# Count groups 0 and 1 stored plainly, two count tiles summed on VectorE, and a reordered start and one copying engine in the third network's attention

## The edit

Three groups of edits.

*Counts.* Groups 0 and 1 are stored with plain indirect DMAs, without adding. After all groups have landed, ACT loads tiles 0 and 1 of `cnt_tab` at once, SP loads the same two tiles of `cnt_odd` into `LCO` (in the space of `PT`), and DVE adds them. POOL sums tiles 2 to 9 first, and 0 and 1 last, once the loads are done.

*Start of the third attention.* `CWS` moves to the bottom of the working space, so `SPLIT_WORDS` falls to 1416: the early bias load takes 8584 words, but waits for the split (`cws_ready`); the late one takes 1416. The load of tile 1 waits for the second tile's queries (`q_in1`). In `STACK_ORDER` the moves (0, 1) and (1, 2) change places, and POOL copies the second tile's queries ahead of the last two key moves. For the first tile ACT splits these queries at head 4 in place of 2, DVE at 5 in place of 3.

*Copy in the third attention.* ACT copies all 1250 turned columns; DVE's copy and the waits for `t_out_d` go.

```diff
+SUM_ORDER = [*range(2, NT), 0, 1]
-STACK_ORDER = [(1, 0), (1, 1), (0, 0), (1, 2), (0, 1), (0, 2)]
+STACK_ORDER = [(1, 0), (1, 1), (0, 0), (0, 1), (1, 2), (0, 2)]
...
+        LCO = view(aPT, P, 2, N)
...
+        CWS = [view(r + k * D, SK, D).bitcast(BF16) for k in (1, 0)]
+        SPLIT_WORDS = r + D - aR; r += 2 * D
         CWR = view(r, SK, 2 * D); r += 2 * D
         CWH, CWM = [view(r + k * D, SK, D).bitcast(BF16) for k in range(2)]; r += 2 * D
-        CWS = [view(r + k * D, SK, D).bitcast(BF16) for k in range(2)]; r += 2 * D
-        SPLIT_WORDS = r - aR
...
+                if L == 0:
+                    wait(sp, S["grp_done"], t("grp_done"))
+                    for k in range(2):
+                        sp.wait_ge(S[f"counted{k}"], 16 * EC // 2)
+                    for i in range(2):
+                        load_tile(sp, LCO[:, i, :], odd_rows[i], f"lct_in{i}")
...
+            wait(sp, S["cws_ready"], at("qkv2")("cws_ready"))
             load_tile(sp, BIA[1].rearrange("p d h -> p (d h)")[:, SPLIT_WORDS:], bia_rows[0][:, SPLIT_WORDS:], "bia_first")
...
+                if i == 1:
+                    sp.wait_ge(S["q_in1"], 64)
...
-                                          in_=NGRP[:, k:k + 1], in_offset=None, bounds_check=N * N + E - 1, oob_is_err=True,
-                                          compute_op=ALU.add).then_inc(S[f"counted{g % 2}"], 16)
+                    if g < 2:
+                        o = gp.indirect_dma_start(out=table, out_offset=where, in_=NGRP[:, k:k + 1], in_offset=None,
+                                                  bounds_check=N * N + E - 1, oob_is_err=False)
+                    else:
+                        o = gp.indirect_dma_start(out=table, out_offset=where, in_=NGRP[:, k:k + 1], in_offset=None,
+                                                  bounds_check=N * N + E - 1, oob_is_err=True, compute_op=ALU.add)
...
-            for i in range(NT):
-                if i >= 2:
-                    gp.wait_ge(S[f"cnt_sum{i % 2}"], 16 * (i // 2))
+            for n, i in enumerate(SUM_ORDER):
+                if n >= 2:
+                    gp.wait_ge(S[f"cnt_sum{i % 2}"], 16 * (n // 2))
+                if i < 2:
+                    gp.wait_ge(S[f"lct_in{i}"], 64)
...
             double_queries(0)
             move_keys(3)
-            move_keys(4)
-            gp.wait_ge(S["k_moved1"], 16 * KC * 3)
             gp.wait_ge(S["k_moved0"], 16 * KC * 2)
             double_queries(1)
+            move_keys(4)
             move_keys(5)
...
+                    if i < 2:
+                        step(v.tensor_tensor(c, c, LCO[:, i, :], ALU.add))
...
-                    if 1 <= n <= steps:
+                    if 1 <= n <= steps and not third:
                         take_blocks(n - 1)
...
-                    if third and n % heads == 3 and n < steps - heads:
+                    if third and n % heads == (3 if n >= heads else 5) and n < steps - heads:
...
-                act.wait_ge(S[f"cnt_sum{i % 2}"], 16 * (i // 2 + 1))
-                if i >= 2:
+                if i < 2:
+                    for k in range(2):
+                        act.wait_ge(S[f"counted{k}"], 16 * EC // 2)
+                else:
+                    act.wait_ge(S[f"cnt_sum{i % 2}"], 16 * (i // 2))
...
-                        act.activation(pairs(PT[:, m % 2, :])[:, 2:5, :], halves(m % 2)[:, 2:5, :], ACT.Copy).then_inc(S["t_out_a"], 1)
+                        mine = slice(0 if heads == BH else 2, 5)
+                        act.activation(pairs(PT[:, m % 2, :])[:, mine, :], halves(m % 2)[:, mine, :], ACT.Copy).then_inc(S["t_out_a"], 1)
...
-                        if heads == BH and h == 2 and i + 1 < NT:
+                        if heads == BH and h == (2 if i else 4) and i + 1 < NT:
```

More of the change, by code:

```diff
@@ L271, in att_stage @@
             n = heads * NT
-            stage(name, s_done=n, max_ready=n, negmax=n, p_ready=n, t_done=n, t_out_a=n, t_out_d=n, pv_done=n,
+            stage(name, s_done=n, max_ready=n, negmax=n, p_ready=n, t_done=n, t_out_a=n, t_out_d=n if heads < BH else 0, pv_done=n,
                   o_ready=NT, oT_done=NT, oT_out=NT, **more)
@@ L281, in build @@
             logs = dict(lc_pre=NT, lc_log=NT, lc_ready=NT, lc_saved0=8 * NT, lc_saved1=8 * NT) if L == 0 else {}
-            att_stage(f"att.{L}", 4, w3_in=16, hi_ready=1, w_ready=1, oT_hi=NT, lct_in0=16 * NT, lct_in1=16 * NT, **logs)
+            att_stage(f"att.{L}", 4, w3_in=16, hi_ready=1, w_ready=1, oT_hi=NT, lct_in0=16 * NT + (0 if L else 32), lct_in1=16 * NT + (0 if L else 32), **logs)
             stage(f"wo.{L}", w4_in=16, w5_in=16, hi_ready=2, w_ready=1, upd_done=NT, x_upd=NT)
@@ L419, in _ @@
                 if L == LAYERS - 1:
+                    for k in range(2):
+                        sp.wait_ge(S[f"cnt_sum{k}"], 16 * NT // 2)
                     load_counts(0)
@@ L545, in _ @@
                 for k in range(G * g, G * g + G):
-                    gp.indirect_dma_start(out=(cnt_odd if g % 2 else cnt_tab)[:, :], out_offset=bass.IndirectOffsetOnAxis(ap=WIDX[:, k:k + 1].bitcast(U32), axis=0),
-                                          in_=NGRP[:, k:k + 1], in_offset=None, bounds_check=N * N + E - 1, oob_is_err=True,
-                                          compute_op=ALU.add).then_inc(S[f"counted{g % 2}"], 16)
+                    table, where = (cnt_odd if g % 2 else cnt_tab)[:, :], bass.IndirectOffsetOnAxis(ap=WIDX[:, k:k + 1].bitcast(U32), axis=0)
+                    if g < 2:
[4 more added lines that the diff above has]
+                                                  bounds_check=N * N + E - 1, oob_is_err=True, compute_op=ALU.add)
+                    o.then_inc(S[f"counted{g % 2}"], 16)
             for k in range(2):
                 gp.wait_ge(S[f"counted{k}"], 16 * EC // 2)
-            for i in range(NT):
-                if i >= 2:
-                    gp.wait_ge(S[f"cnt_sum{i % 2}"], 16 * (i // 2))
+            for n, i in enumerate(SUM_ORDER):
[3 more added lines that the diff above has]
+                    gp.wait_ge(S[f"lct_in{i}"], 64)
                 gp.dma_start(cnt_rows[i], odd_rows[i], accum_op=ALU.add, max_dma_last_dim=4 * N).then_inc(S[f"cnt_sum{i % 2}"], 16)
@@ L1017, in log_counts @@
                 if part == 0:
-                    wait(v, S[f"lct_in{i % 2}"], t(f"lct_in{i % 2}"), 32 * (i // 2 + 1))
+                    wait(v, S[f"lct_in{i % 2}"], t(f"lct_in{i % 2}"), 32 * (i // 2 + 2))
+                    if i < 2:
+                        step(v.tensor_tensor(c, c, LCO[:, i, :], ALU.add))
                     v.tensor_scalar(c, c, float(2.0 ** -60), 0.0, ALU.max, ALU.add, accum_out=DEG[:, i:i + 1]).then_inc(S["lc_pre"], 1)
@@ L1811, in scores @@
                         wait(pe, S["t_out_a"], t("t_out_a"), n - 1)
-                        wait(pe, S["t_out_d"], t("t_out_d"), n - 1)
+                        if split_at is not None:
+                            wait(pe, S["t_out_d"], t("t_out_d"), n - 1)
                     if split_at is not None:
@@ L1849, in product @@
                     wait(pe, S["t_out_a"], t("t_out_a"), n + 1)
-                    wait(pe, S["t_out_d"], t("t_out_d"), n + 1)
+                    if split_at is not None:
+                        wait(pe, S["t_out_d"], t("t_out_d"), n + 1)
                     if h == 0 and i >= 2:
```

## What the kernel has to compute

```python
def _sparse_attention(x, src, dst, wq, bq, wk, bk, wv, bv, wo, bo):
    q = (x @ wq + bq).reshape(N, H, Dh) * Dh ** (-0.5)
    k = (x @ wk + bk).reshape(N, H, Dh)
    v = (x @ wv + bv).reshape(N, H, Dh)
    scores = jnp.einsum('ehd,ehd->eh', q[src], k[dst])
    smax = jax.ops.segment_max(scores, src, num_segments=N)
    ex = jnp.exp(scores - smax[src])
    denom = jax.ops.segment_sum(ex, src, num_segments=N)
    attn = ex / denom[src]
    out = jax.ops.segment_sum(attn[:, :, None] * v[dst], src, num_segments=N)
    return out.reshape(N, D) @ wo + bo
...
def _L2_gnn_ref(x, edge_index, att_bias, ...):
    z = _layernorm(x, ln_att_g, ln_att_b)
    ...
    s = jnp.einsum('ehd,ehd->eh', q[src], k[dst]) / np.sqrt(D) + att_bias
    m = jax.ops.segment_max(s, src, num_segments=n)
    p = jnp.exp(s - m[src])
    ...
edge_index = jnp.stack([src, dst])
h = jnp.maximum(_layernorm(x, axis=-1), 0.0)
x = x + _L0_gnn_ref(h, edge_index, node_vec1, ...)
h = jnp.maximum(_layernorm(x, axis=-1), 0.0)
x = x + _L1_gnn_ref(h, ..., edge_index)
h = jnp.maximum(_layernorm(x, axis=-1), 0.0)
x = x + _L2_gnn_ref(h, edge_index, edge_attr_8, ...)
h = jnp.maximum(_layernorm(x, axis=-1), 0.0)
x = x + _L3_gnn_ref(h, edge_index, ...)
```

## Where the time went without the edit

| | us |
|---|---|
| median of 3 runs (3182.21 to 3183.76) | 3183.55 |
| the profiled execution | 3188.36 |
| its span in the profile | 3186.5 |
| PE busy in the span | 2842.1 (89%) |
| DVE busy | 1712.8 (54%) |
| ACT busy | 1122.3 (35%) |
| POOL busy | 819.4 (26%) |

### Its profile

One profiled execution on the slowest core, in us unless ns is written; L12 is line 12 of the kernel. 1 busy time (PEld: TensorE's weight loads), 2 busy tenths in 40 slices (PEclk: granted clock), 3 DMA queues, 4 the chain that ended last, 5 costly groups with the idle time before them and its releaser, 6 DMA issues.

```text
span 3186.5 us, 41655 instructions
## 1 busy us (share of the span) xinstructions
PE 2842.1 (89%) x16876; PEld 2332.2 (73%) x16876; DVE 1712.8 (54%) x3312; ACT 1122.3 (35%) x1646; POOL 819.4 (26%) x596
## 2 busy tenths in 40 slices
PE   2787719999999999999999999999999699999998
PEld 2676519987889877899778997664548588886754
DVE  7896216667455475555654555524054477775332
ACT  0013216644355442454423554302023344443310
POOL 4888851012224420144120442110001100000000
PEclk9999959999999999999999999999999799998999
DMA  7432259761011111111110112520022665643130
GB/s 231 73 67 34 21 90 319 266 235 47 5 45 35 37 28 36 36 34 26 47 36 28 34 27 71 138 64 13 19 93 69 140 144 141 142 105 111 35 94 32
DMA packets 132765, 258.64 MB, mean 81 GB/s; under 512 B 82853, under 2 KB 85334, under 8 KB 126848
## 3 DMA queue, kind: packets, MB, share of 16 engines
q1 hardware_dynamic: 31905, 157.49, 17.9%
q0 software_dynamic: 94592, 72.52, 11.1%
q10 hardware_dynamic: 6078, 25.97, 2.2%
HBM read 163.39 MB, written 90.15 MB: 80 GB/s over the span
## 4 chain that ended last, share of the span: by engine, by line
PE 69%; DVE 13%; POOL 7%; issue 6%; DMA 3%; ACT 3%; ACTq 0%; POOLq 0%; DVEq 0%; SPq 0%
PE banks L1855 11%; PE banks L1755 8%; PE banks L1844 6%; PE banks L1931 5%; DVE arena L1060 4%; PE banks L1764 4%; PE banks L1766 3%; PE banks L1765 3%; PE banks L1774 3%; PE banks L1775 3%; PE banks L1776 3%; POOL cnt_odd L546 3%; PE banks L1822 2%; PE banks L1824 2%; PE banks L1823 2%
## 5 line engine op out<-in xcount | busy, mean ns | idle before, releaser
L1855 PE MATMUL banks<-arena 125*125 125x128 f32 (+1 forms) x4800 | 565.0, 274 | 0.0
L1855 PEld LDWEIGHTS banks<-arena 125*125 125x125 f32 x4800 | 549.2, 190 | 0.0
L1060 DVE CUSTOM_DVE_ANT_0 arena<-banks,arena 125x1250 f32<-125x1250 f32 x240 | 427.5, 1781 | 5.0 <-issue 4.7
L1844 PE MATMUL banks<-arena 125*125 125x125 f32 x2400 | 312.4, 279 | 120.8 <-ACT arena L1610 120.5
L571 POOL DMA_INDIRECT bia_tab<-arena x160 | 199.0, 1244 | 835.3 <-DVE arena L1034 792.7
L1844 PEld LDWEIGHTS banks<-arena 125*125 125x125 f32 x2400 | 290.6, 194 | 124.9 <-ACT arena L1610 124.9
L1603 ACT ACTIVATE arena<-banks 125x750 f32<-125x750 f32 x240 | 190.9, 795 | 507.8 <-PE banks L1844 503.8
L1610 ACT ACTIVATE arena<-arena 125x1250 f32<-125x1250 f32 x240 | 320.9, 1337 | 81.7 <-DVE arena L1063 81.2
L1755 PE MATMUL banks<-arena 128*125 128x512 f32 (+1 forms) x640 | 268.6, 571 | 5.7 <-DVE arena L967 3.2
L566 POOL DMA_INDIRECT arena<-bia_tab,arena x160 | 201.3, 1258 | 138.1 <-DMA bia_tab<-arena 95.4
L1968 PE MATMUL banks<-arena 125*125 125x25 bf16 (+1 forms) x1280 | 154.8, 262 | 88.7 <-DVE arena L1134 88.2
(11 more groups left out here) (275 smaller groups left out, 5204.7 us busy)
## 6 DMA issues: line engine op xcount, KB each, us to landing
bia_tab<-arena POOLq DMA_DIRECT2D x9, 5000.0 KB, 62.8
arena<-bia_tab SPq DMA_DIRECT2D x9, 4375.0 KB
arena<-in_w SPq DMA_DIRECT2D x32, 1024.0 KB, 5.0
arena<-lc_tab SPq DMA_DIRECT2D x30, 546.9 KB
arena<-key_dram SPq DMA_DIRECT2D x19, 500.0 KB, 4.1
cnt_tab<-arena ACTq DMA_DIRECT2D x1, 6187.5 KB, 28.1
cnt_odd<-arena ACTq DMA_DIRECT2D x1, 6187.5 KB, 42.4
cnt_tab<-cnt_odd POOLq DMA_DIRECT2D x10, 610.4 KB, 8.9
```

The lines of the kernel that those rows point to most:

```text
L1060: v.tensor_tensor_reduce(out=pairs(PR[:, n % 2, :]), in0=halves(n % 2), in1=add, scale=1.0, scalar=-3.0e38, op0=ALU.add, op1=ALU.max, accu ...
L1844: o = pe.transpose(hv[:, j // 2, (j % 2) * P:(j % 2 + 1) * P], PR[:, n % 2, j * P:(j + 1) * P], IDENT[0:P, 0:P])
L1855: o = pe.matmul(bank(6 + i % 2)[:, h * dh:(h + 1) * dh], PT[:, n % 2, j * P:(j + 1) * P], V[:, j, h * dh:(h + 1) * dh], start=(j == 0), st ...
```

## Timing with the edit

Change in run time: -1.7%.

The changed kernel takes 3130.39 us, the median of four runs (3128.65 to 3131.83); the kernel before, run beside it, 3183.66. The ratio is 0.9831, with a 95% interval of 0.9814 to 0.9848. The profiled execution took 3130.12 us, its span is 3128.2 us. The forecast was 3130.

What follows compares the result with a forecast made beforehand. PE was taken as full except at the start, before layer 0 and in a dent at 2470 to 2550 us. 3188.36 - 12 - 18 - 24 = 3134.4 us profiled, 4.8 us lower as median: 3130 us; range 3112 to 3148.

Steps and rivals of the forecast that it cites:

- Stores: Counts on POOL: plain stores let group 2 start at 84.5 us in place of 94.29, gaining 9.8 us.
- Two tiles on DVE: Between last count and layer 0's first maximum: loads and DVE additions replace the first sums, gaining 2 us.
- 11 to 17 us: Table loads after the last count: time forecast from their start, with twice the bytes and a larger share.
- the loss of 2.2 us: Table loads before layer 0: result if SP's two added loads are paid in full on the shared engines.
- Start of the third attention: Third attention's first steps: stall 14.2 us gone, first maximum 2 us earlier, slow clock 2 us; 18 us gained.
- Part 1: Counts up to layer 0: plain stores and the two tiles added on DVE together gain 12 us.
- The rival of the stuck keys: Third attention's start: key move ends with tile 1's bias, step 0 starts 18 us late; 3147 us, chance 0.12.
- One engine copies: Third attention's steady steps: ACT copies all columns, eight steps take 37.1 us against 39.47; 24 us gained.
- ACT becomes the bound: Third attention's steps: copy, exponential and turn in sequence set the pace; 3195 us at 2.8 us copy, chance 0.03.
- 4.70 us a step: Third attention: another wait adds 0.2 us between scores and exponential, halving the copy's gain; 3142 us, chance 0.10.
- Part 3: Third attention's steady steps: copying by ACT alone gains 24 us, bounds 0 and 32 us.
- The sum: Whole kernel: gains of 12, 18 and 24 us give 3134.4 us profiled, 4.8 us less for the median: 3130 us.

Runs made afterwards that it cites:

- the two variants: Changed kernel with POOL's sums held until the table loads landed, 3139.08 us; changed kernel with SP's table loads behind its weights, 3141.26 us.
- Part 3 undone: Changed kernel with DVE copying two of five blocks again and PE waiting for both copies: 3166.59 us, ratio 0.9886.

## Afterwards

### Why the prediction was right or wrong, step by step

*Stores.* Right in size on the recorded pair of traces (9.5 of 9.8 us), by another sum; in the group of the run that undid it 4.7 to 8.2 us. Group 2 started at 86.82 us, not 84.5: the zeros released group 1 at 68.51 us, not 66.9, and one store was held for 6.05 us. Of the 9.5 us this makes 7.5; the other 2.0 lie between group 2's start and the last count, 143 DMAs further, where the fastest is 0.02 us shorter. But that stretch took 338.4 to 343.7 us in the twelve traces with the stores and 341.0 and 342.0 in the two without, so it cannot be counted on.

*Two tiles on DVE.* The size held (1.1 us there, 2 us in the run that undid it, 2 forecast), the account of it did not. I let the loads compete with the sums alone. That step was wrong: without any sum the last load still took 13.2 us. I also missed SyncE's queue: I costed the new wait by what it lets through and did not name what stands behind it, 1.5 MB of weights. What that costs is not shown, as undoing it gained 1.2 us, within the spread of the unaltered kernel. That the loads came out inside 11 to 17 us was then in part luck. The Trainium skill, "Trainium Kernel Development and Optimization", Key Constraints, says that DMAs of SP, ACT and POOL share the engines; shares of 1.00 to 1.05 in the changed kernel and the two variants fit that, yet the loss of 2.2 us that the prediction worked out from it for this half did not come, as the first sums had left the path.

*Start of the third attention.* Right: with the 10.6 us of Part 1 taken off, scores 0 were due at 2469.4 us and began at 2469.41, so close by luck: from layer 0's first maximum to maximum 0 alone the three traces of the changed kernel took 2021.0 to 2028.9 us. The stall of 14.15 us is gone, undoing brings back 13.76, and the whole part is 18.4 us by that run against 18. The rival of the stuck keys is real where the bias is issued ahead of the move, and was priced too low: 25.0 us more idle ahead of scores 0 and 28.6 in the median, not 18. It stays away because SyncE waits for the queries.

*One engine copies.* Right: 37.02 us for eight maxima against 37.1, 23.6 us against 24. The copy was 1.21 us, not 1.33. What I put at 0.9 us for uncovered query splits is there as 0.48 us of idle and a step of 5.18 us in eight; moving them gained 0.7 us in eight steps. "ACT becomes the bound" has the mechanism that I gave, copy + 1.5 + 1.29 us: 5.22 us measured at two copies of 2.35 us. Its price was too low, as splits and output rows come on top, 1.4 us in eight steps. Two sums among these rivals were off as well: 2.8 us of copy gives 3206 us by the prediction's own terms, not 3195, and 4.70 us a step takes some 17 of Part 3's 24 us, not half.

*The sum.* 54 us were forecast on the profiled spans and 58.3 came. The 4.9 us at the end were no term of mine. They hang on the clock of the last products: at 1.2 GHz before and in two of the four variants with one part undone, at 2.4 GHz in the other two and in all three traces of the changed kernel. Neither the pace nor the start of the attention decides it alone: it kept 2.4 GHz with Part 3 undone, and fell where only the two-tile sum was undone. Whether the change has a part in it stays open, as no kernel was seen with both. I had also taken 4.8 us off, as the median of before lies that far below its profiled execution; in the changed kernel the two agree within 0.3 us. These two steps, a term left out and a difference carried over, failed in opposite directions, and 3130 met 3130.39 partly for that reason.

### What to carry to other kernels

Where a wait is put into a queue, list what is queued behind it, bytes included: here 1.5 MB of weights slid beside the loads on the path, as two rows of SyncE show, though their cost is not clear of the spread. Before a small transfer on the path is issued behind a large one that can wait, hold the large one back: here one semaphore wait on its queue was worth 28.6 us. An engine's idle time is no room as such; follow the loop of copy, exponential and turn, and put side work where that loop is waiting elsewhere.

### What the hardware showed that was not expected

The accumulating indirect DMAs took 1.962 or 1.963 us at the fastest in the twelve traces with plain stores ahead of them, and 1.984 and 1.985 in the two without; the cause is open. Transfers of 62.5 KB, issued behind a load of 5 MB, took 27.7 us, eleven times their usual 2.5. The granted clock stood at 0.50 under the last products of the third attention in five of the fourteen traces. TensorE had stood 1.24 to 1.82 us for the last turn in these five, and 1.27 to 1.41 us in the others, so neither this nor the pace before it tells the two apart.
